# Four graph layers in one program: relation one-hots read from PSUM, two node stages merged in chunks, edge batches written out

## The chip, the cores and the metric

The program runs on one core of one Trainium2 chip. The metric is device time in microseconds (us) of one execution. The engines are called PE (matrix multiplies; its weight loads are listed as PEld), DVE (vector), ACT (scalar activations), POOL (gpsimd) and SP (sync); the last issues plain DMAs, and POOL issues the indirect ones. SBUF and PSUM are the two on-chip memories.

## The reference, cut to what matters

6250 nodes with 256 features and 100,000 edges, sorted by destination, go through four layers; each is `x = x + layer(relu(layernorm(x)), edges)`.

```python
# layer 0: weighted sum of projected rows
support = h @ W0;  x += segment_sum(w[:, None] * support[dst], src) + b0
# layer 1: 16 relations, gated
msg = (h @ W1[r])[src] * norm * sigmoid(h @ g[r])[src];  x += relu(segment_sum(msg, dst))
# layer 2: attention over 4 heads, self loops, one softmax over ALL edges
h2 = h @ W2;  s = a_src . leaky(h2[src]) + a_dst . leaky(h2[dst])
x += segment_sum(h2[src] * softmax(s, axis=0), dst) + b2
# layer 3: attention over 8 heads, softmax per destination
h3 = h @ W3;  e = leaky(a_src . h3[src] + a_dst . h3[dst])
x += relu(segment_sum(h3[src] * softmax_by_dst(e), dst) + b3)
```

## The kernel before, in words

Nodes lie in 49 tiles of 128 (NT = 49), `x` stays in SBUF as 128 x 49 x 256, and so does `agg`, the sums of a layer. Edges are cut into steps of at most 128 edges with one destination tile, and eight steps (G = 8) make a batch; there are 104 batches (NBAT). The stages run one after the other with a barrier between them: `prepare`, `nodes` 0, `scatter_edges`, `finish_scatter`, `nodes` 1, `relation_edges`, `nodes` 2, `attention_edges` 2, `finish_global`, `nodes` 3, `attention_edges` 3, `finish_local`.

**Edge stages.** In each of the four, every engine walks through the 104 batches by `batches` (L82): it writes out the first few batches (two in `scatter_edges`, four in the others), runs a hardware loop (L86) whose body is that many batches, and writes out the last few. Inside the loop, semaphore values and addresses hang on the loop's register. POOL issues one indirect DMA per step: rows of a table are gathered (L801 in `relation_edges`, L963 in both attention stages), or sums are scattered with an add (L732). The order of the rest is given by semaphores. In `scatter_edges` DVE fetches a batch's fields (L661), makes the destination one-hot `S` by one comparison over 128 x 1024 (L664), eight weighted one-hots `M` (L667), eight counts (L671) and the row index (L676 to L681). In `relation_edges` DVE computes an index (L812), fetches the fields (L817), and makes the weighted one-hot `S` of the next batch in two operations over 128 x 1024, a comparison (L821) and a multiplication (L824); PE multiplies `S` with the gathered rows (L864) and DVE adds the product to `agg` (L843). In `attention_edges` DVE weighs the rows (L1160) after ACT's exponential, rescales (L1172, L1174), adds (L1181), and scans for running maxima (L1068 to L1103); its first operation in a loop body is L1157.

**Node stages.** `nodes(layer)` takes the statistics of all 49 tiles (L517), the standard deviation (L466 on ACT), and then per tile: normalise (ACT, L473), transpose (PE, L588), copy to SBUF (ACT L479 where there is attention, DVE L538 else), multiply by the weights (PE, L597), copy out of PSUM (ACT, L503). With attention, DVE multiplies the row with both attention vectors (L565), sums by head (L566) and copies the scores (L570 to L573); for layer 2 it first applies the leaky function (L563). SP stores the row into `head_table` (L443); there are two row buffers, and ACT writes a row only when the store of the tile two before has landed.

**`finish_global`** ends layer 2: some 20 small DVE operations on 128 x 392 scores, with a maximum over partitions on POOL (L1389), exponentials on ACT and a sum over partitions on PE, give the factors `m` and `own` (to L1371). Then five DVE operations over the whole 128 x 12544: `agg *= m` (L1380), `h *= own` (L1381), `h += agg` (L1382), `h += bias` (L1383), `x += h` (L1384), where `h` is `head_table` loaded back in one DMA (L1343) and the bias comes by one behind it (L1344).

## Time and profile before

| | us |
|---|---|
| three runs | 6365.45, 6366.95, 6368.83; median 6366.95 |
| the profiled execution | 6360.82 |
| its span, first to last instruction | 6359.0 |
| busy in the span: PE / DVE / POOL / ACT | 4158.8 (65%) / 3951.9 (62%) / 3773.2 (59%) / 2031.7 (32%) |

The busy shares are averages over twelve stages with different limits, so no engine stands out. The last chain of waits covers only `finish_local`, because the stages are closed by barriers. So each stage has to be read by itself. DMA_INDIRECT records are POOL's share of an indirect DMA (it writes the transfers' descriptors); the transfer follows. "issue" as a releaser means that the profile shows nothing that the engine waited for.

### The profile page before, as it was taken

Reading aid. Unit: us, or ns where it says so; the run is one execution under the profiler, and the core shown is the slowest. Engines: PE = TensorE matmul, PEld = TensorE weight load, DVE = VectorE, ACT = ScalarE, POOL = GpSimd, SP = SyncE. Lnnn points to the kernel's source line nnn. Section 1 sums busy time; section 2 is a strip of 40 time slices with the busy share of each in tenths; the row PEclk is TensorE's granted clock in tenths of the full one; section 3 lists DMA queues with packets and bytes.
Section 4 is the critical chain, followed back from the end, with each engine's and each line's share of the span. In section 5 each row is a group of like instructions: output and inputs, shape, how many; then the busy total and the mean of one; then the engine's idle time right before and its main releaser. Section 6 shows DMA issues by size and latency. Waiting matters only on the chain. (4 is left out here: it accounts for less than half of the span.)

```text
span 6359.0 us, 88176 instructions
## 1 busy us (share of the span) xinstructions
PE 4158.8 (65%) x13609; PEld 2650.1 (42%) x13610; DVE 3951.9 (62%) x13629; ACT 2031.7 (32%) x5887; POOL 3773.2 (59%) x3386
## 2 busy tenths in 40 slices
PE   1645454555509999789888854666666257777774
PEld 0544444444404444333333333444444135555553
DVE  2444444444452222466666677888888879999998
ACT  0322222222202222100000024555555157666663
POOL 2488888888820000377777724777777027777773
PEclk9877777777759999855555567787888587777777
DMA  5767676766673444333333322444444135555553
GB/s 188 167 103 106 103 106 103 106 105 103 103 210 132 145 145 145 124 101 101 101 101 101 101 59 86 112 111 111 111 112 111 54 96 161 157 156 157 161 156 113
DMA packets 492510, 766.84 MB, mean 121 GB/s; under 512 B 69206, under 2 KB 383980, under 8 KB 492262
## 3 DMA queue, kind: packets, MB, share of 16 engines
q0 software_dynamic: 240736, 445.53, 33.1%
q1 hardware_dynamic: 251606, 319.83, 15.6%
q14 instruction: 155, 1.27, 0.1%
q8 instruction: 13, 0.21, 0.0%
HBM read 505.58 MB, written 265.39 MB: 121 GB/s over the span
## 5 line engine op out<-in xcount | busy, mean ns | idle before, releaser
L963 POOL DMA_INDIRECT a_rows<-head_table,a_index x1664 | 1596.7, 960 | 544.9 <-issue 379.3
L732 POOL DMA_INDIRECT sums<-e_sums,e_index x832 | 1309.7, 1574 | 420.4 <-DMA sums<-e_sums,e_index 170.8
L801 POOL DMA_INDIRECT e_rows<-msg_table,e_index x832 | 828.9, 996 | 1088.5 <-DVE e_index L812 836.2
L1286 PE MATMUL a_psum<-a_rows,a_S 128*128 128x272 f32 (+1 forms) x3328 | 1195.9, 518 | 78.1 <-DVE agg L1181 75.9
L864 PE MATMUL e_psum<-e_rows,e_S 128*128 128x256 f32 x1664 | 948.2, 680 | 148.9 <-DMA e_rows<-msg_table,e_index 98.2
L1286 PEld LDWEIGHTS a_psum<-a_rows,a_S 128*128 128x128 f32 x3328 | 806.5, 258 | 290.9 <-DVE agg L1181 122.8
L694 PE MATMUL e_psm<-e_M,e_S 128*128 128x128 f32 x1664 | 384.3, 424 | 758.9 <-DVE e_unused L671 758.9
L1181 DVE TENSOR_TENSOR agg<-agg,a_psum 128x128 f32 (+2 forms) x3328 | 801.1, 284 | 98.8 <-PE a_psum L1286 66.1
L864 PEld LDWEIGHTS e_psum<-e_rows,e_S 128*128 128x128 f32 x1664 | 402.0, 298 | 695.1 <-DMA e_rows<-msg_table,e_index 348.6
L694 PEld LDWEIGHTS e_psm<-e_M,e_S 128*128 128x128 f32 x1664 | 357.0, 326 | 799.4 <-issue 773.1
L608 PE MATMUL n_pm<-agg,n_hT 128*128 128x512 f32 x1568 | 687.3, 596 | 0.0
L843 DVE TENSOR_TENSOR agg<-agg,e_psum 128x128 f32 x1664 | 381.8, 283 | 281.3 <-PE e_psum L864 276.6
L681 DVE TENSOR_TENSOR e_index<-e_off,e_stage 128x8 int32<-128x8 f32 x104 | 17.9, 172 | 835.0 <-DMA sums<-e_sums,e_index 835.0
L991 ACT ACTIVATE a_S<-col_no,a_stage 128x128 f32<-128x128 f32 x1664 | 508.0, 388 | 0.1
L1160 DVE TENSOR_TENSOR a_rows<-a_rows,a_bank_top 128x2048 f32<-128x2048 f32 x208 | 471.8, 2268 | 0.0
L608 PEld LDWEIGHTS n_pm<-agg,n_hT 128*128 128x128 f32 x1568 | 295.2, 191 | 353.0 <-issue 353.0
L466 ACT ACT_TABLE_LOAD x3 | 3.8, 1283 | 1371.0 <-DVE n_var L525 1371.0
L547 DVE TENSOR_TENSOR n_msg<-n_pm,n_gate 128x512 f32<-128x512 f32 x196 | 135.5, 691 | 492.9 <-PE n_pm L608 492.9
L700 PE MATMUL e_psum<-agg,e_SM 128*128 x1664 | 430.1, 417 | 0.1
L713 ACT COPY e_SM<-e_psm 128x512 f32<-128x512 f32 x208 | 121.7, 585 | 925.1 <-PE e_psm L694 925.1
L1269 PE MATMUL a_bank_join<-ident,a_join_up 1*72 1x1 f32 x208 | 35.5, 170 | 561.1 <-DVE a_join_down L1085 561.1
L700 PEld LDWEIGHTS e_psum<-agg,e_SM 128*128 128x128 f32 x1664 | 355.3, 220 | 52.5 <-issue 0.2
(208 smaller groups left out, 5487.6 us busy)
## 6 DMA issues: line engine op xcount, KB each, us to landing
msg_table<-n_msg SPq DMA_DIRECT2D x49, 2048.0 KB, 7.5
e_srow<-src_step SPq DMA_DIRECT2D x104, 512.0 KB
a_loc_row<-loc_step SPq DMA_DIRECT2D x104, 512.0 KB
a_rows<-head_table,a_index POOLq DMA_INDIRECT x1664
sums<-n_zero SPq DMA_DIRECT2D x4, 6400.0 KB, 41.1
f_part<-sums SPq DMA_DIRECT2D x28, 896.0 KB
sums<-e_sums,e_index POOLq DMA_INDIRECT x832
e_rows<-msg_table,e_index POOLq DMA_INDIRECT x832, 2.7
```

The costliest lines, as they stand in the source:

```text
L608: last = nc.tensor.matmul(pm[slot][:, :], hT[:, par, c, :], w[:, c, p * 2 * F:(p + 1) * 2 * F], start=c == 0, stop=c == 1)
L694: last = nc.tensor.matmul(p_sm[half][:, g % 4, :], S[:, u, g, :], M[:, u, g, :], start=True, stop=True)
L700: last = nc.tensor.matmul(p_sum[pair][:, g % 2, :], SM[:, u, g, :], t["agg"][:, bass.ds(tile[g], 1), 0:F].rearrange("p a f -> p (a f)"), s ...
L732: nc.gpsimd.indirect_dma_start(t["sums"][k][:, :], bass.IndirectOffsetOnAxis(ap=index[:, u, g:g + 1], axis=0), sums[:, u, g, :], None, com ...
L801: nc.gpsimd.indirect_dma_start(rows[:, u, g, :], None, t["msg_table"][:, :], bass.IndirectOffsetOnAxis(ap=index[:, u, g:g + 1], axis=0)).t ...
L843: nc.vector.tensor_tensor(row[:, cols], row[:, cols], p_sum[g // 2][:, g % 2, cols], ALU.add).then_inc(added, 1)
L864: last = nc.tensor.matmul(p_sum[g // 2][:, g % 2, :], S[:, u % 2, g, :], rows[:, u, g, :], start=True, stop=True)
L963: nc.gpsimd.indirect_dma_start(rows[:, u, g, 0:F + H], None, t["head_table"][:, :], bass.IndirectOffsetOnAxis(ap=index[:, u, g:g + 1], axi ...
L991: last = nc.scalar.activation(S[:, u, g, :], t["col_no"][:, :], ACT.Abs, bias=stage[:, u, g, LOC:LOC + 1], scale=-1.0)
L1160: nc.vector.tensor_tensor(feats, feats, weight, ALU.mult).then_inc(s["weighed"], 1)
L1181: nc.vector.tensor_tensor(here[:, cols], here[:, cols], p_sum[g % 4][:, cols], ALU.add).then_inc(s["added"], 1)
L1286: nc.tensor.matmul(p_sum[g % 4][:, 0:WL], S[:, u, g, :], rows[:, u, g, 0:WL], start=True, stop=True).then_inc(s["sum_done"], 1)
```

## The change

1. `batches` no longer loops: all batches of all four edge stages are written out for every engine, so addresses and semaphore values are constants (except the destination tile's number, which is still loaded).
2. `relation_edges` copies the column numbers into a PSUM bank once; `S` is made by eight operations of 128 x 128 from there, each comparing and multiplying at once.
3. `nodes` 2 loads layer 2's bias and lets POOL add it to each tile of `x` after that tile has been normalised.
4. `finish_global` and `nodes` 3 become one stage, `middle`. The score part stays. Then `x` is finished in seven chunks of seven tiles (three DVE operations of 128 x 1792; the multiplication of the old rows by `own` goes to POOL), and each chunk's statistics, normalisation, transposes, multiplications and stores follow while DVE is on the next chunk. Layer 3's attention vectors are folded into its weight matrix at the start, 16 more columns, so that the scores come out of the multiplication and the per-tile operations L565 and L566 go. There are four row buffers in place of two, and POOL copies the destination scores.

In the cut diff `load` and the store loop of `middle` are SP's, the folding (which stands behind the sending of the maximum to POOL) and the loop over chunks are DVE's, `scale_old` (128 x 1792, `old_h *= own`) and the copies are POOL's, `take` and what follows is ACT's.

```diff
 def batches(eng, body, unroll):
-    for u in range(unroll):
-        body(0, u)
-    with eng.Fori(1, NBAT // unroll - 1) as it:
+    for it in range(NBAT // unroll):
         for u in range(unroll):
             body(it, u)
-    for u in range(unroll):
-        body(NBAT // unroll - 1, u)
...
+            if attention:
+                @block.gpsimd
+                def _(pool):
+                    pool.wait_ge(bias_in, 16)
+                    for i in range(NT):
+                        pool.wait_ge(normed[i % 2], i // 2 + 1)
+                        last = nc.gpsimd.tensor_tensor(t["x"][:, i, :], t["x"][:, i, :], bias[:, :], ALU.add)
...
-                    nc.vector.tensor_tensor(S[:, u % 2, :, :], stage[:, u % 2, :, LOC].unsqueeze(2).to_broadcast(wide),
-                                            t["col_no"][:, :].unsqueeze(1).to_broadcast(wide), ALU.is_equal).then_inc(staged, 1)
-                    dve.wait_ge(staged, b * 2 + 2)
-                    nc.vector.tensor_tensor(S[:, u % 2, :, :], S[:, u % 2, :, :], stage[:, u % 2, :, W1].unsqueeze(2).to_broadcast(wide),
-                                            ALU.mult).then_inc(made, 1)
+                    for g in range(G):
+                        last = nc.vector.tensor_scalar(S[:, u % 2, g, :], p_col[:, 0:P], stage[:, u % 2, g, LOC:LOC + 1],
+                                                       stage[:, u % 2, g, W1:W1 + 1], ALU.is_equal, ALU.mult)
+                    last.then_inc(made, 1)
...
+def middle(nc, t, ins):
+    TC = 7
+    NC = NT // TC
+    RR = 4
...
+            def _(sp):
+                def load(c):
+                    freed(sp, s["old_used"], c - 1)
+                    sp.dma_start(old_h[:, c % 2, :, :], head_rows[:, chunk(c), 0:F]).then_inc(h_in[c % 2], 16)
...
+                for i in range(NT):
+                    if i % TC == 0 and i // TC + 2 < NC:
+                        load(i // TC + 2)
+                    sp.wait_ge(taken[i % 2], i // 2 + 1)
+                    sp.dma_start(head_rows[:, i, :], row[:, i % RR, 0:F + H]).then_inc(stored[i % RR], 16)
...
+                dve.wait_ge(s["w_in"], 16)
+                dve.wait_ge(s["att_in"], 32)
+                for c in range(2):
+                    link(nc.vector.tensor_tensor(folded[:, :, :], w[:, c, 0:F].unsqueeze(1).to_broadcast([P, 2, F]), att[:, :, :], ALU.mult))
+                    link(nc.vector.reduce_sum(w[:, c, F:W].rearrange("p (k h) -> p k h", k=2), folded[:, :, :].rearrange("p k (h d) -> p k h d", h=H), AX.X))
...
+                for c in range(NC):
+                    some = chunk(c)
+                    feats, xs, st = agg[:, some, 0:F], x[:, some, :], stats[:, c % 2, :, :]
+                    link(nc.vector.tensor_tensor(by_head(feats), by_head(feats), spread(m[:, some, :]), ALU.mult))
+                    link(nc.vector.tensor_tensor(xs, xs, feats, ALU.add))
+                    dve.wait_ge(s["old_scaled"], c + 1)
+                    nc.vector.tensor_tensor(xs, xs, old_h[:, c % 2, :, :], ALU.add).then_inc(s["old_used"], 1)
+                    dve.wait_ge(s["old_used"], c + 1)
+                    for k in range(TC):
+                        nc.vector.bn_stats(st[:, k, :], x[:, c * TC + k, :]).then_inc(s["stat_done"], 1)
...
+                    dve.wait_ge(s["std_ready"], c + 1)
+                    link(nc.vector.reciprocal(rstd[:, some], std[:, :]))
+                    nc.vector.scalar_tensor_tensor(shift[:, some], mean[:, :], -0.5, rstd[:, some], ALU.mult, ALU.mult).then_inc(s["scale_ready"], 1)
...
+                scale_old(0)
+                scale_old(1)
+                for c in range(NC):
+                    for i in range(c * TC, (c + 1) * TC):
+                        pool.wait_ge(taken[i % 2], i // 2 + 1)
+                        nc.gpsimd.tensor_copy(t["dst_score"][:, i, :], row[:, i % RR, F + H:W]).then_inc(s["dst_set"], 1)
+                        if i == c * TC + 3 and c + 2 < NC:
+                            scale_old(c + 2)
...
+                def take(i):
+                    act.wait_ge(prod[i % 2], i // 2 + 1)
+                    if i >= RR:
+                        act.wait_ge(stored[i % RR], 16 * (i // RR))
+                        act.wait_ge(s["dst_set"], i - RR + 1)
+                    nc.scalar.copy(row[:, i % RR, :], pm[i % 2][:, 0:W]).then_inc(taken[i % 2], 1)
...
+                for i in range(NT):
+                    if i % TC == 0:
+                        act.wait_ge(s["var_ready"], i // TC + 1)
+                        nc.scalar.activation(std[:, :], var[:, :], ACT.Sqrt, bias=eps[:, 0:1]).then_inc(s["std_ready"], 1)
+                        act.wait_ge(s["scale_ready"], i // TC + 1)
...
+                    if i >= 1:
+                        copy(i - 1)
+                    if i >= 2:
+                        take(i - 2)
...
         attention_edges(nc, t, ins, 2)
-        finish_global(nc, t, ins)
-        nodes(nc, t, ins, 3)
+        middle(nc, t, ins)
         attention_edges(nc, t, ins, 3)
```

## Rows read from the trace of the kernel before

**Rows 1.** Busy time by stretch (relation, nodes 2, attention 3), with granted clock.
```profile
core 0: us, PE busy (x) PEld busy (x) DVE busy (x) ACT busy (x) POOL busy (x), PEclk, DMA share, GB/s
...
2626.00:3731.00 1105.00, 948.18 (x1664) 402.03 (x1664) 689.26 (x2082) 0.00 (x0) 828.92 (x832) 0.54 0.34 99
3731.00:3879.00 148.00, 80.36 (x294) 52.38 (x294) 122.30 (x352) 59.69 (x149) 0.00 (x0) 0.80 0.14 48
...
5185.60:6306.00 1120.40, 802.60 (x3328) 595.74 (x3328) 1023.58 (x3861) 758.78 (x2289) 795.87 (x833) 0.77 0.52 153
```
**Rows 2.** POOL's groups by line: busy us, mean ns | idle before, releasers.
```profile
L251 POOL DMA_INDIRECT prep_rows<-w_blk,prep_block_of x14 | 13.2, 943 | 4.3 <-issue 4.3
...
L801 POOL DMA_INDIRECT e_rows<-msg_table,e_index x832 | 828.9, 996 | 1088.5 <-DVE e_index L812 836.2 <-issue 251.0 <-PE e_psum L864 1.2
...
L963 POOL DMA_INDIRECT a_rows<-head_table,a_index x832 | 801.4, 963 | 255.6 <-issue 186.4 <-PE a_psum L1286 67.7 <-DVE a_index L1060 1.5
...
L963 POOL DMA_INDIRECT a_rows<-head_table,a_index x832 | 795.3, 956 | 289.3 <-issue 192.9 <-PE a_psum L1286 81.8 <-DVE a_index L1060 14.6
```
**Rows 3.** POOL's indirect DMAs by line: duration ns min/median/max, first and last start.
```profile
L801 POOL DMA_INDIRECT e_rows<-msg_table,e_index x832: 942/946/1973, 2629.0 to 3710.1; - x167
...
L732 POOL DMA_INDIRECT sums<-e_sums,e_index x787: 1542/1542/2083, 260.2 to 1738.5; - x197
...
L732 POOL DMA_INDIRECT sums<-e_sums,e_index x28: 1542/1542/1561, 1742.2 to 1792.1; - x28
```
**Rows 4.** Timeline of scatter, DVE and POOL: start us, us, engine, line [idle before].
```profile
910.16 1.23 DVE L664 TENSOR_TENSOR e_S<-e_stage,col_no 128x1024 f32<-128x1024 f32 x1 [0.20 <-DVE e_stage L661]
...
911.29 1.54 POOL L732 DMA_INDIRECT sums<-e_sums,e_index  x1 [0.31 <-issue]
...
924.99 0.27 DVE L661 COPY e_stage<-edges 128x48 f32 x1 [0.37 <-issue]
925.49 1.22 DVE L664 TENSOR_TENSOR e_S<-e_stage,col_no 128x1024 f32<-128x1024 f32 x1 [0.23 <-DVE e_stage L661]
...
926.07 2.06 POOL L732 DMA_INDIRECT sums<-e_sums,e_index  x1 [0.30 <-issue]
```
**Rows 5.** Waits of DVE in attention 2 (us, times, longest); the queue that fetches instructions.
```profile
DVE a_growth L1157 <- issue: 63.7, 23, 3.2
...
q14 instruction: 155, 1.27, 0.1%
```
**Rows 6.** Timeline from layer 2's end to layer 3's edges: start us, us, engine, line.
```profile
4966.96 0.40 SPq L1343 DMA_DIRECT2D f_h<-head_table  x1
...
4981.53 0.57 DVE L1371 TENSOR_TENSOR f_own<-f_own,f_q 128x392 f32<-128x392 f32 x1
4988.57 13.22 DVE L1380 TENSOR_TENSOR agg<-agg,f_m 128x12544 f32<-128x12544 f32 x1 [6.48 <-DMA f_bias<-in_L_gnn_b]
...
5041.61 13.22 DVE L1384 TENSOR_TENSOR x<-x,f_h 128x12544 f32<-128x12544 f32 x1
...
5056.17 16.11 DVE L517 BATCH_NORM_STATS2 n_stats<-x  x49 [0.24 <-issue]
...
5076.32 1.09 ACT L473 ACTIVATE n_h<-x,n_shift,n_rstd 128x256 f32<-128x256 f32 x2 [0.78 <-DVE n_shift L528]
...
5172.32 0.38 ACT L503 ACTIVATE n_row<-n_pm 128x256 f32<-128x256 f32 x1 [0.54 <-DMA head_table<-n_row]
...
5182.74 0.16 DVE L573 COPY n_row<-n_score 128x8 f32<-128x8 f32 x1
...
5185.77 0.18 DVE L1051 MEMSET a_z<- 128x144 f32 x1 [2.87 <-PEq L65]
```
**Rows 7.** ACT's normalisations of two neighbouring pairs in nodes 0; DVE's and POOL's nearest operations.
```profile
170.72 0.60 ACT L473 ACTIVATE n_h<-x,n_shift,n_rstd 128x256 f32 x1
...
173.34 0.60 ACT L473 ACTIVATE n_h<-x,n_shift,n_rstd 128x256 f32 x1
...
L236 POOL TENSOR_SCALAR_AFFINE_SELECT ident<-ident 128x128 f32<-128x128 f32 x1 | 0.3, 283 | 0.0
```

More of the change, by code:

```diff
@@ L330, in nodes @@
     name = f"n{layer}_"
-    attention = layer >= 2
+    attention = layer == 2
     pairs = R // 2 if layer == 1 else 0
@@ L363, in nodes @@
         if attention:
-            heads = 4 if layer == 2 else H
+            heads = 4
+            bias, bias_in, biased = sb("bias", [P, F]), sem("bias_in"), sem("biased")
             att = sb("att", [P, 2, F])
@@ L373, in nodes @@
         emptied = [sem(f"emptied{i}") for i in range(4)]
[L374 removed]
+        n_weights = {0: 1, 1: 2, 2: 3}[layer]
         def pipeline(eng, first, second):
@@ L421, in _ @@
                 else:
-                    src = ins[weight] if layer != 3 else ins[weight].rearrange("f h d -> f (h d)")
-                    sp.dma_start(w[:, :, :], src.rearrange("(c p) o -> p c o", p=P)).then_inc(weights_in, 16)
+                    sp.dma_start(w[:, :, :], ins[weight].rearrange("(c p) o -> p c o", p=P)).then_inc(weights_in, 16)
                 if layer == 2:
@@ L428, in _ @@
                                      a[0, :, k * 64:(k + 1) * 64].partition_broadcast(P)).then_inc(weights_in, 16)
-                if layer == 3:
-                    for k, n in enumerate(("L3_gnn_att_src", "L3_gnn_att_dst")):
-                        sp.dma_start(att[:, k, :], flat(ins[n]).partition_broadcast(P)).then_inc(weights_in, 16)
+                    sp.dma_start(bias[:, :], ins["L2_gnn_b"].partition_broadcast(P)).then_inc(bias_in, 16)
                 def store(it, par):
@@ L551, in finish @@
                         feats = row[:, par, 0:F]
-                        base = 5 if layer == 2 else 3
-                        k0 = (it * 2 + par) * base + n_links
+                        k0 = (it * 2 + par) * 5 + n_links
                         k = 0
@@ L577, in _ @@
                 if attention:
-                    dve.wait_ge(chain, n_links + NT * (5 if layer == 2 else 3))
+                    dve.wait_ge(chain, n_links + NT * 5)
             @block.tensor
@@ new lines, in copy @@
+                def copy(i):
+                    freed(act, prod[i % 2], i // 2)
+                    act.wait_ge(turned[i % 2], i // 2 + 1)
+                    nc.scalar.copy(hT[:, i % 2, :, :].rearrange("p c n -> p (c n)"), pT[i % 2][:, 0:F]).then_inc(copied[i % 2], 1)
+                for i in range(NT):
[3 more added lines that the diff above has]
+                        act.wait_ge(s["scale_ready"], i // TC + 1)
+                    freed(act, turned[i % 2], i // 2)
+                    nc.scalar.activation(h[:, i % 2, :], t["x"][:, i, :], ACT.Relu, bias=shift[:, i:i + 1], scale=rstd[:, i:i + 1]).then_inc(normed[i % 2], 1)
+                    if i >= 1:
+                        copy(i - 1)
+                    if i >= 2:
+                        take(i - 2)
@@ L1399, in _, with turn @@
+                copy(NT - 1)
+                take(NT - 2)
+                take(NT - 1)
             @block.tensor
             def _(pe):
-                pe.wait_ge(part_ready, 1)
-                nc.tensor.matmul(pz[:, 0:H], t["ones"][:, :], part[:, :], start=True, stop=True).then_inc(z_ready, 1)
+                pe.wait_ge(s["part_ready"], 1)
+                nc.tensor.matmul(pz[:, 0:H], t["ones"][:, :], part[:, :], start=True, stop=True).then_inc(s["z_ready"], 1)
+                def turn(i):
+                    pe.wait_ge(normed[i % 2], i // 2 + 1)
+                    freed(pe, copied[i % 2], i // 2)
+                    for c in range(2):
+                        last = nc.tensor.transpose(pT[i % 2][:, c * P:(c + 1) * P], h[:, i % 2, c * P:(c + 1) * P], t["ident"][:, :])
+                    last.then_inc(turned[i % 2], 1)
@@ new lines, in multiply @@
+                def multiply(i):
+                    pe.wait_ge(copied[i % 2], i // 2 + 1)
+                    freed(pe, taken[i % 2], i // 2)
+                    for c in range(2):
+                        last = nc.tensor.matmul(pm[i % 2][:, 0:W], hT[:, i % 2, c, :], w[:, c, :], start=c == 0, stop=c == 1)
+                    last.then_inc(prod[i % 2], 1)
+                pe.wait_ge(s["folds_set"], 1)
+                turn(0)
+                for i in range(1, NT):
+                    turn(i)
+                    multiply(i - 1)
```

129 lines of the change are left out of this document (81 added, 48 removed).

## The prediction

> **What bounds the kernel now.** I read the page first: no engine is busy for more than two thirds of the span, and the last chain covers only the final stage. Since barriers close the stages, the next view is the busy time by stretch [rows 1], then POOL's groups by line, because POOL issues every gather and scatter. In straight code ahead of the edge stages an indirect DMA costs POOL 0.943 us plus 4.3/14 = 0.31 us to the next [rows 2]. In relation the gap is 251.0/832 = 0.30 us and is put down to nothing but issue; the median record is 0.946 us [rows 2, 3]. So a batch of eight can't take POOL under 8 x 1.248 = 9.98 us, and 104 batches 1038 us. From the first to the last gather relation took 3710.1 + 1.0 - 2629.0 = 1082 us [rows 3]. POOL waits for nobody there: it is the bound. The same holds in the scatter (1.542 + 0.30 us each) and nearly in attention 2. In attention 3 POOL waits for a_psum and a_index too (81.8 and 14.6 us) [rows 2], with DVE busy 1023.58 of 1120.4 us [rows 1]: two engines share the bound.
>
> What is over the floor in relation? The mean record is 996 ns against a median of 946: 832 x 0.050 = 41 us, with single records up to 1973 ns [rows 2, 3]. The timeline of the scatter shows what stretches a record [rows 4]: the one at 926.07 starts inside L664 (925.49 to 926.71) and takes 2.06 us; the one at 911.29 starts where L664 ends (911.39) and takes 1.54. POOL needs something that this DVE operation holds. The second point is why it happens once per loop turn (two batches): at 924.99 DVE waited 0.37 us for issue, the jump back, and that shifts L664 into the record's start. After the loop, in the 28 records of the straight tail, the longest is 1561 ns against 2083 in the loop [rows 3]. In attention 2 the jump costs DVE 63.7/23 = 2.8 us each [rows 5], but POOL has no wait to match, so it is hidden.
>
> Between the edges of layers 2 and 3 the chip works in line: DVE is alone for five whole-array operations, then the statistics, then the tiles [rows 6].
>
> **The change part by part**, against the profiled 6360.8 us (6359.0 span plus 1.8; the median of the runs shown is 6.1 above it, so I add 6 at the end).
>
> Scatter, written out: without the jump L664 should keep the place that it has in the second batch of a turn. 49 stretched records x (2.06 - 1.54) = **-25 us** (50 turns, one of them followed by the tail). Ends: -25, and +28 if L664 falls late in each of the 104 batches (55 more records x 0.52).
>
> Relation, one-hots from PSUM: L821 and L824 go, the only long DVE operations there with two SBUF inputs; L843, which reads one PSUM input, covers most of the time today while records stay at 946 at the median. I take all of the stretch: **-41 us**; the floor allows no more. Other end: the new operations hold POOL as the old did and only the jump's part goes, as in the scatter, 25 turns x 0.52 = -13. The new DVE time costs nothing: two operations go, eight of 128 columns come; DVE is busy 689 of 1105 us [rows 1], under POOL's 9.98 per batch. PE, at a granted clock of 0.54 (close to its lower level, 1.2 GHz), is busy 948.18/104 = 9.1 us per batch: under 9.98, but it is next in line.
>
> Attention 2 and 3, written out: the 2.8 us jumps are hidden by POOL and bring nothing themselves. Stretched records cost 832 x (963 - 946) = 14 and 832 x (956 - 946) = 8 us, POOL's waits beyond 832 x 0.302 = 251 are 4 and 38 us [rows 2]. At best all goes (-17, -45); at worst each batch's fixed rhythm puts a DVE operation on a record's start and they lose what relation loses today (+27, +33). The chain DVE, ACT, DVE per batch is untouched, so I take little: **-5 and -10**.
>
> Instruction fetch: the queue moved 1.27 MB in 155 packets [rows 5]; the written-out code is fetched once in place of turns that fetch again in attention 2. I cost it at nothing because the straight tail keeps POOL's rhythm [rows 3]; the price without that cover is a rival below.
>
> Nodes 2: 49 adds of 128 x 256 on POOL, waiting for the normalisation; nothing else is queued on POOL there, and only the stage's end waits for the last. The trace has no such POOL operation; the nearest row is a one-input POOL operation of 128 columns, 283 ns [rows 7], so about 0.57 us per add. Ends: 0 (beside other work) and 49 x 0.57 = +28 if DVE stands still meanwhile; DVE is busy 122.3 of 148.0 us [rows 1], so it can't hide it. DVE's two-input operations fill under half of a tile: **+10**. SP issues one bias load more ahead of the stores: nothing.
>
> Middle. Before, from the end of L1371 (4982.1) to the next stage's first operation (5185.8): 203.7 us. It holds 6.5 us waiting for the bias behind the 6.3 MB load, five operations of 13.2, 16.1 of statistics, 4.0 to the first normalisation, and 49 tiles in 106.4 us, 2.17 each, where ACT waits for the landed store of the second last row [rows 6]. After:
> - Folding costs about 2 us ahead (its loads wait behind one chunk, not seven; what is queued behind is the subtraction of the maximum, which waits for POOL anyway).
> - Chunk 0 on DVE: 3 x 13.22/7 = 5.7, statistics 16.11/7 = 2.3, scalars 2; POOL must first scale the old rows, 14 x 0.283 = 4.0, beside the first two operations. With mutual blocking 12 us.
> - First standard deviation with its table load: 2.5 of today's 4.0.
> - Seven chunks of seven tiles. In nodes 0, without stores, two tiles take 2.62 us, 1.31 each [rows 7], with the copy on DVE; here ACT copies, and products have 272 columns, so I take 1.65, nearer to that than to 2.17, as four row buffers end the wait for the store. With 1.2 us at each boundary (ACT's root, then DVE's scalars): 7 x (11.55 + 1.2) = 89. DVE's next chunk, 5.7 + 2.3 + 2.5 = 10.5 us, hides under that.
> - Last copies, stores, POOL's copies, barrier: 6.
>
> Sum 111.5: **-92 us**. Ends: pace 2.17 gives 7 x 16.4 = 115 and -66; pace 1.31 leaves DVE's 10.5 per chunk as the bound, 73, and -108. SP's queue: each later chunk's load of 0.9 MB stands ahead of a store, about 3 us at the rate of the 6.3 MB load (issued at 4966.96; DVE, which waits for it and the bias behind it, starts at 4988.57: 21 us) [rows 6]; four buffers, 6.6 us, cover it. Without that, once per chunk, 15 us.
>
> One rule speaks against both POOL additions. The rows show that a POOL record starting inside L664 grows by most of what is left of L664 [rows 4]; no row shows DVE waiting for POOL. The Trainium skill (SBUF — State Buffer, "SBUF: two separate sides") says that DVE and GpSimd share a port pair as an exclusive lock, held for the whole instruction of whichever came first, also for DVE operations with two SBUF inputs. By it, the two POOL additions would cost as in the first rival, 6234.
>
> Sum: -25 - 41 - 5 - 10 + 10 - 92 = -163; 6360.8 - 163 = 6198, plus 6: **6204 us**.
>
> **The rivals.**
> 1. POOL's new operations stop DVE. Nodes 2 then loses 28, not 10; in the middle 4.0 more per chunk make DVE's 14.5 exceed 12.75, 7 x 1.75 = 12. Sum +30: 6234. For it: records stretched by DVE show a shared resource. Against: in the scatter's tail DVE's L671 reads two SBUF inputs beside the records, and none is stretched.
> 2. PSUM one-hots still hold POOL: relation gains 13, 6232. Against: L843's PSUM reads.
> 3. The new rhythm puts L664 on a record's start in every batch: +28 for -25, 6257. Against: the tail.
> 4. Slower: written-out code starves. Each engine must fetch all its code; if a fetch isn't early enough it costs what DVE's jump shows, 2.8 us, and on POOL nothing hides that. One fetch per four batches, 104 in four stages, is 288 us: 6492. It decides from 163/104 = 1.6 us per fetch on. Against: the tail, and attention 2's first four batches, in straight code, with no such wait.
>
> **How the numbers follow.** Forecast 0.72, rivals 0.10, 0.06, 0.07 and 0.05. Range: the best ends (-25 - 41 - 17 - 45 - 108 = -236) give 6131, unlikely together; 6140 to 6270 takes in rivals 1 to 3 and leaves out rival 4 and small tails. A measurement tells 0.2% (13 us) from no change. Faster 0.93: the forecast, rivals 1 to 3, less 0.02 for mixtures of bad ends; same 0.02; slower 0.05, rival 4.
>
> **What would show it.** Scatter and relation records without a second group (max near 1.56 and 1.0 us; 14.78 and 9.98 us per batch); no 2.8 us issue waits of DVE; the end of L1371 to layer 3's edges near 112 us with 1.65 us per tile; nodes 2 near 158 us. I am wrong if relation's mean record stays near 996 ns, if POOL shows issue gaps over 1 us, or if the middle is over 150 us.

## The result, and the profile after

The changed kernel takes 6210.42 us (median of four runs, 6205.09 to 6213.75) against 6367.89 us for the kernel before (four runs on the same chip). The ratio is 0.9754, 95% interval 0.9742 to 0.9765: faster by 2.5%. The forecast was 6204. The profiled execution has a span of 6205.8 us.

First the busy time by stretch of the changed kernel: scatter, relation, nodes 2 (from the last gather of relation to the first of attention 2), the middle stage (likewise, between the attentions), attention 3. The columns are those of [rows 1].

```profile
229.00:1785.00 1556.00, 784.51 (x3302) 691.99 (x3300) 659.78 (x3066) 363.54 (x621) 1302.02 (x832) 0.73 0.72 105
2620.00:3660.00 1040.00, 863.53 (x1659) 385.72 (x1659) 684.89 (x2694) 0.00 (x0) 786.83 (x832) 0.61 0.37 105
3660.00:3847.00 187.00, 98.84 (x300) 62.60 (x300) 157.88 (x371) 60.30 (x152) 40.98 (x51) 0.65 0.13 41
4893.00:5051.20 158.20, 90.92 (x365) 65.36 (x364) 122.24 (x243) 67.05 (x183) 47.44 (x59) 0.79 0.29 89
5051.00:6117.00 1066.00, 768.51 (x3241) 567.88 (x3241) 984.01 (x3743) 743.65 (x2257) 798.19 (x832) 0.77 0.55 161
```

POOL's groups by line of the changed kernel, up to the end of the middle stage (to be held against [rows 2]), and its indirect DMAs by line with minimum, median and maximum (against [rows 3]):

```profile
L733 POOL DMA_INDIRECT sums<-e_sums,e_index x832 | 1302.0, 1565 | 421.0 <-DMA sums<-e_sums,e_index 189.3 <-ACT e_sums L719 169.8 <-issue 61.9
L965 POOL DMA_INDIRECT a_rows<-head_table,a_index x832 | 792.0, 952 | 255.6 <-issue 180.7 <-PE a_psum L1288 73.4 <-DVE a_index L1062 1.5
L803 POOL DMA_INDIRECT e_rows<-msg_table,e_index x832 | 786.9, 946 | 1088.4 <-DVE e_index L814 854.7 <-issue 228.2 <-PE e_psum L866 5.5
L462 POOL TENSOR_TENSOR x<-x,n_bias 128x256 f32<-128x256 f32 x49 | 40.4, 826 | 132.4 <-ACT n_h L477 132.4
L1463 POOL TENSOR_TENSOR m_old_h<-m_old_h,m_own 128x1792 f32<-128x1792 f32 x7 | 24.5, 3500 | 11.0 <-DVE m_own L1430 8.8 <-DMA m_old_h<-head_table 2.2
```

```profile
L733 POOL DMA_INDIRECT sums<-e_sums,e_index x832: 1550/1553/2517, 229.1 to 1783.2; - x167
...
L803 POOL DMA_INDIRECT e_rows<-msg_table,e_index x832: 942/946/1028, 2620.0 to 3659.1; - x167
```

Relation's gathers no longer have a second group: the longest takes 1028 ns where it took 1973. The scatter still has some long records, and its median rose from 1542 to 1553 ns. Stage by stage, edge stages from the start of POOL's first indirect DMA to the end of the last, and what lies between them:

| us | before | after | change | forecast |
|---|---|---|---|---|
| scatter | 1563.2 | 1555.7 | -7.5 | -25 |
| relation | 1082.1 | 1040.1 | -42.0 | -41 |
| nodes 2 | 170.2 | 187.0 | +16.8 | +10 |
| attention 2 | 1055.5 | 1046.2 | -9.3 | -5 |
| middle | 250.9 | 158.0 | -92.9 | -92 |
| attention 3 | 1083.1 | 1065.7 | -17.4 | -10 |
| all the rest | 1154.0 | 1153.2 | -0.8 | 0 |

The changes make -153.1 us, as the spans do (6359.0 to 6205.8); the forecast was -163. Three rows of the table were off by some 7 us or more: the scatter (17.5), attention 3 (7.4) and nodes 2 (6.8). The middle stage, though right as a sum, turns out to be right by two errors.

Nodes 2, groups by line: first DVE's two long operations of the kernel before, then the changed kernel, then two neighbours of the changed kernel's timeline (start, length):

```profile
L565 DVE TENSOR_TENSOR n_weighed<-n_act_h,n_att 128x512 f32<-128x512 f32 x49 | 33.9, 692 | 1.7
...
L563 DVE SCALAR_TENSOR_TENSOR n_act_h<-n_row 128x256 f32<-128x256 f32 x49 | 20.8, 425 | 11.0 <-ACT n_row L503 10.6 <-issue 0.2
```

```profile
L567 DVE TENSOR_TENSOR n_weighed<-n_act_h,n_att 128x512 f32<-128x512 f32 x49 | 47.2, 963 | 1.7
L462 POOL TENSOR_TENSOR x<-x,n_bias 128x256 f32<-128x256 f32 x49 | 40.4, 826 | 132.4 <-ACT n_h L477 132.4
...
L565 DVE SCALAR_TENSOR_TENSOR n_act_h<-n_row 128x256 f32<-128x256 f32 x49 | 26.8, 546 | 8.4 <-ACT n_row L507 4.7 <-issue 3.5
```

```profile
3715.23 0.73 POOL L462 TENSOR_TENSOR x<-x,n_bias 128x256 f32<-128x256 f32 x1 [1.25 <-ACT n_h L477]
3715.26 1.25 DVE L567 TENSOR_TENSOR n_weighed<-n_act_h,n_att 128x512 f32<-128x512 f32 x1
```

The product with the attention vectors took 692 ns before and takes 963. Where it starts just behind POOL's addition (3715.26 against 3715.23) it takes 1.25 us, ending 0.55 us after the addition: what it would have taken alone, 0.69, less 0.14. The two don't share, one waits. The Trainium skill (SBUF — State Buffer, "SBUF: two separate sides") says this of the port pair that DVE and GpSimd share: whoever comes first has it for the whole instruction. The trace agrees: here the addition came first, by 0.03 us.

The timeline of the middle stage shows the same more clearly (changed kernel; ACT's L1502 is the normalisation, L1489 the copy of a finished row):

```profile
4941.16 0.57 DVE L1430 TENSOR_TENSOR m_own<-m_own,m_q 128x392 f32<-128x392 f32 x1
...
4941.82 8.39 POOL L1463 TENSOR_TENSOR m_old_h<-m_old_h,m_own 128x1792 f32<-128x1792 f32 x2 [8.76 <-DVE m_own L1430]
4942.24 4.91 DVE L1436 TENSOR_TENSOR agg<-agg,m_m 128x1792 f32<-128x1792 f32 x1
4947.19 4.91 DVE L1437 TENSOR_TENSOR x<-x,agg 128x1792 f32<-128x1792 f32 x1
4952.13 2.02 DVE L1439 TENSOR_TENSOR x<-x,m_old_h 128x1792 f32<-128x1792 f32 x1
...
4959.61 1.09 ACT L1502 ACTIVATE m_h<-x,m_shift,m_rstd 128x256 f32<-128x256 f32 x2 [0.47 <-DVE m_shift L1452]
...
4965.64 0.60 ACT L1502 ACTIVATE m_h<-x,m_shift,m_rstd 128x256 f32<-128x256 f32 x1
...
4966.78 0.60 ACT L1502 ACTIVATE m_h<-x,m_shift,m_rstd 128x256 f32<-128x256 f32 x1
...
4968.06 0.60 ACT L1502 ACTIVATE m_h<-x,m_shift,m_rstd 128x256 f32<-128x256 f32 x1
...
4968.36 3.25 POOL L1463 TENSOR_TENSOR m_old_h<-m_old_h,m_own 128x1792 f32<-128x1792 f32 x1
...
4968.57 3.06 DVE L1448 SCALAR_TENSOR_TENSOR m_diff<-m_diff 128x7 f32<-128x7 f32 x1
...
5046.00 0.39 ACT L1489 COPY m_row<-m_pm 128x272 f32<-128x272 f32 x1 [0.53 <-PE m_pm L1527]
...
5049.28 0.18 DVE L1053 MEMSET a_z<- 128x144 f32 x1 [13.63 <-PEq L65]
```

The first two of DVE's operations take 4.91 us beside POOL's scaling, the third, alone, 2.02. Later an operation on seven columns, 0.17 us by itself, takes 3.06, until POOL's ends. DVE loses 5.8 us in the first chunk (11.84 for three operations of 2.02) and some 12 in five later ones: there the four kinds of small operations that can meet POOL's take 600 ns in the mean in place of 166, 7 x 4 x 0.44.

### The profile page after: what moved, and what is told of

It reads as the page before. It is cut to its first block and busy times, and to the rows that moved or that the text cites. A ratio compares the mean times of both kernels' runs of the same rounds, so it can differ in the third digit from the quotient of the medians.

```text
span 6205.8 us, 72989 instructions
## 1 busy us (share of the span) xinstructions
PE 4102.0 (66%) x13609; PEld 2656.2 (43%) x13609; DVE 3901.3 (63%) x14117; ACT 2016.1 (32%) x5893; POOL 3803.6 (61%) x3491
## 5 line engine op out<-in xcount | busy, mean ns | idle before, releaser
L803 POOL DMA_INDIRECT e_rows<-msg_table,e_index x832 | 786.9, 946 | 1088.4 <-DVE e_index L814 854.7
L1288 PE MATMUL a_psum<-a_rows,a_S 128*128 128x272 f32 (+1 forms) x3328 | 1216.3, 526 | 69.0 <-DVE agg L1183 67.6
L866 PE MATMUL e_psum<-e_rows,e_S 128*128 128x256 f32 x1664 | 867.1, 637 | 188.0 <-DMA e_rows<-msg_table,e_index 113.8
L1288 PEld LDWEIGHTS a_psum<-a_rows,a_S 128*128 128x128 f32 x3328 | 823.5, 264 | 282.6 <-DVE agg L1183 112.7
L866 PEld LDWEIGHTS e_psum<-e_rows,e_S 128*128 128x128 f32 x1664 | 387.2, 284 | 668.0 <-DMA e_rows<-msg_table,e_index 283.3
L682 DVE TENSOR_TENSOR e_index<-e_off,e_stage 128x8 int32<-128x8 f32 x104 | 18.0, 173 | 853.8 <-DMA sums<-e_sums,e_index 853.7
L843 DVE TENSOR_TENSOR agg<-agg,e_psum 128x128 f32 x1664 | 381.6, 284 | 274.9 <-PE e_psum L866 267.9
L1162 DVE TENSOR_TENSOR a_rows<-a_rows,a_bank_top 128x2048 f32<-128x2048 f32 x208 | 471.8, 2268 | 0.0
L1271 PE MATMUL a_bank_join<-ident,a_join_up 1*72 1x1 f32 x208 | 35.6, 171 | 539.1 <-DVE a_join_down L1087 539.1
```

The lines of the kernel that those rows point to most:

```text
L803: nc.gpsimd.indirect_dma_start(rows[:, u, g, :], None, t["msg_table"][:, :], bass.IndirectOffsetOnAxis(ap=index[:, u, g:g + 1], axis=0)).t ...
L843: nc.vector.tensor_tensor(row[:, cols], row[:, cols], p_sum[g // 2][:, g % 2, cols], ALU.add).then_inc(added, 1)
L866: last = nc.tensor.matmul(p_sum[g // 2][:, g % 2, :], S[:, u % 2, g, :], rows[:, u, g, :], start=True, stop=True)
L1162: nc.vector.tensor_tensor(feats, feats, weight, ALU.mult).then_inc(s["weighed"], 1)
L1288: nc.tensor.matmul(p_sum[g % 4][:, 0:WL], S[:, u, g, :], rows[:, u, g, 0:WL], start=True, stop=True).then_inc(s["sum_done"], 1)
```

## The experiments

Unless said otherwise one profiled execution each; the kernel before took 6359.96 to 6372.70 us beside them. Stages are measured as in the table.

**One-hots alone.** The kernel before with `relation_edges` as changed, loops kept:

```diff
-                    nc.vector.tensor_tensor(S[:, u % 2, :, :], stage[:, u % 2, :, LOC]..., t["col_no"]..., ALU.is_equal)
-                    nc.vector.tensor_tensor(S[:, u % 2, :, :], S[:, u % 2, :, :], stage[:, u % 2, :, W1]..., ALU.mult)
+                    for g in range(G):
+                        last = nc.vector.tensor_scalar(S[:, u % 2, g, :], p_col[:, 0:P], ..., ALU.is_equal, ALU.mult)
```

> The kernel before with the PSUM one-hots of relation alone, loops kept. My theory: the two-input one-hots were the only thing that stretched POOL's gathers there, so relation from first to last gather falls from 1082 to about 1041 us and its mean gather from 996 to 946 ns although the loop's jumps stay; everything else as before, in all about 6326. Rival: half of relation's gain in the changed kernel comes from the written-out code (a steady place of DVE's operations), so with loops relation stays at 1060 to 1069 us, in all about 6345 to 6355.

Relation 1040.6 us, longest gather 1020 ns: the one-hots take the whole stretch away by themselves. Yet the total was 6414.55, 44 us slower than the kernel before beside it. Attention 3, whose code is untouched, rose from 1083.1 to 1188.9 us, and attention 2 fell from 1055.5 to 1046.6. POOL's group in attention 3, DVE's longest wait there, and the queue that fetches instructions in that stretch:

```profile
L964 POOL DMA_INDIRECT a_rows<-head_table,a_index x832 | 793.8, 954 | 396.6 <-PE a_psum L1287 195.0 <-issue 181.5 <-DVE a_index L1061 20.1
```

```profile
DVE a_growth L1158 <- issue: 86.0, 23, 4.6
```

```profile
q14 instruction: 125, 1.02, 0.3%
```

This is the wait that [rows 5] show for attention 2 of the kernel before (63.7 us, 23 times): DVE at the loop's start, once per turn, without its next instruction. In the kernel before the queue moved 124 packets in attention 2 and 10 in attention 3; here 9 and 125. The fetching changed stages, with no edit in either. Only the length of DVE's program ahead of the loops had changed, by 66 instructions.

**A shift and nothing else.** The kernel before with 66 idle memsets of one column each on DVE behind relation, and the same with 116:

```diff
                 dve.wait_ge(zeroed, 2)
+                for k in range(66):
+                    nc.vector.memset(spare[:, k:k + 1], 0.0)
```

> The kernel before, loops and all, with 66 one-column memsets on DVE behind relation's last operation: as many instructions as the PSUM one-hots put into DVE's program ahead of attention 2, and nothing else. Theory (the place of a loop's code decides whether each turn fetches its instructions again, and the one-hots alone only moved the code): attention 2 falls from 1055 to about 1046 us and attention 3 rises from 1083 to about 1189, about 123 instruction packets move from the one to the other, in all about 6460. Rival (the PSUM one-hots or relation's new rhythm disturb attention 3 in another way): both stages stay within 10 us, in all about 6370.

> The same with 116 memsets. Theory: if what counts is where the loop bodies stand against fixed stretches of the program, a shift of 116 instructions lets both loops of DVE fit: few instruction packets in either stage, attention 2 near 1046 and attention 3 near 1083 us, in all about 6360. Rival (any growth of the program ahead of attention 3 costs it): attention 3 near 1189 as with 66.

With 66: 6452.32 us, attention 2 at 1046.7, attention 3 at 1185.4. With 116: 6358.48 us, 1047.5 and 1090.4. POOL's group and the instruction queue in attention 3, first of the shift by 66, then by 116:

```profile
L966 POOL DMA_INDIRECT a_rows<-head_table,a_index x832 | 793.0, 953 | 393.9 <-PE a_psum L1289 189.8 <-issue 184.4 <-DVE a_index L1063 19.8
...
q14 instruction: 125, 1.02, 0.2%
```

```profile
L966 POOL DMA_INDIRECT a_rows<-head_table,a_index x832 | 794.1, 954 | 297.8 <-issue 182.6 <-PE a_psum L1289 96.7 <-DVE a_index L1063 18.6
...
q14 instruction: 10, 0.08, 0.0%
```

So the place of a loop's code decides, and it costs 9 us in attention 2, where DVE is busy for 86% of the stage (kernel before), and some 100 in attention 3, where it is busy for 92%. The Trainium skill (Runtime: NRT & Kernel Launch, "Instruction fetch mechanics") says that a jump to code outside the window of two pages forces a fetch that the engine must wait for. The runs agree in the wait (86.0 us in 23 turns above); how large the window is, none of them shows.

**Written out alone.** The kernel before with the `batches` of the changed one and nothing else.

> The kernel before with all edge batches written out and nothing else changed. My theory: scatter 1563 to about 1555 us, attention 2 1055 to 1046, attention 3 1083 to 1066 (as in the changed kernel: these three gains come from the written-out code alone); relation loses only what the jump caused, 25 turns x 0.52 = 13, 1082 to 1069; in all about 6320. Rival: the jump has no part in relation's stretch, since nearly every record that starts inside the comparison over 1024 columns is stretched, loop or not: relation stays within 5 us of 1082, in all about 6333. Second rival: attention 3's gain of 17 comes from the end of the stage before it, not from its own code: then attention 3 stays near 1083 here.

6363.96 us, 7 less than before. Scatter 1547.7 (-15.5), attention 2 1046.1, attention 3 1074.1; but relation went up by 40.6, to 1122.7, which neither theory had. Attention 3 lies between the theory (1066) and the second rival (1083), and kernels with the same written-out code differ by 11 us there (below), so this doesn't decide between them. The gathers of relation:

```profile
L797 POOL DMA_INDIRECT e_rows<-msg_table,e_index x832: 942/946/1998, 2613.6 to 3735.4; - x167
```

```profile
L797 POOL DMA_INDIRECT e_rows<-msg_table,e_index x832 | 869.5, 1045 | 1088.9 <-DVE e_index L808 859.5 <-issue 226.7 <-PE e_psum L860 2.7
```

Over the records that start inside the two-input comparison (104 here, 105 before), 0.91 us of it is left on average and the record grows by 0.79; before, 0.53 was left and it grew by 0.39. A record seems to need the shared resource some 0.13 us after its start. The straight code has a steady rhythm, and here it is a bad one: the end of each such operation comes later in the record.

**One-hots from SBUF.** The changed kernel, its eight operations reading `col_no` in SBUF:

```diff
-nc.vector.tensor_scalar(S[:, u % 2, g, :], p_col[:, 0:P], ...
+nc.vector.tensor_scalar(S[:, u % 2, g, :], t["col_no"][:, :], ...
```

> The changed kernel with the same eight one-hot operations per batch, but reading the column numbers from SBUF in place of PSUM. Theory A: where the input lies decides; an operation on SBUF alone holds what POOL needs, so gathers that start inside one are stretched: relation between 1050 and 1082 us, mean gather 955 to 996 ns, in all 6220 to 6250. Theory B: only operations with two SBUF tensors as inputs hold it; with one, gathers stay at 946 ns and relation at 1040 us, in all about 6210. For B speak the scatter's weighted one-hots, which read SBUF alone and stretch nearly none of the records that start inside them.

Relation 1043.5 us, 3.4 more than with PSUM; the longest gather grows by a tenth only:

```profile
L803 POOL DMA_INDIRECT e_rows<-msg_table,e_index x832: 942/947/1050, 2620.1 to 3662.7; - x167
```

Theory B, then: it is the second SBUF input, or the length of one operation over 1024 columns, that costs 39 of the 42 us, and PSUM the last 3. In all 6221.85, the rest in attention 3 (1074.8).

The edit doesn't tell the two apart, but the trace of the changed kernel speaks against the length. In its attention stages 372 gathers start with more than 0.2 us left of L1162, which weighs the rows over 2048 columns with one input in SBUF and one in PSUM, and none is stretched. Short operations with two SBUF inputs, such as the rescaling over 128 columns (L1172 before), do stretch gathers. Two SBUF inputs aren't always enough, though: in the scatter 75 records start with some 0.3 us left of L672 (128 columns, two SBUF inputs and a running sum), and none is stretched. All of them start at the very beginning of such an operation; why they escape stays open. One of each (changed kernel):

```profile
4135.59 2.27 DVE L1162 TENSOR_TENSOR a_rows<-a_rows,a_bank_top 128x2048 f32<-128x2048 f32 x1
4135.77 0.95 POOL L965 DMA_INDIRECT a_rows<-head_table,a_index  x1 [0.30 <-PE a_psum L1288]
```

```profile
549.23 0.34 DVE L672 SCALAR_TENSOR_TENSOR e_unused<-e_srow,e_stage,earlier 128x128 f32<-128x128 f32 x1
549.25 1.55 POOL L733 DMA_INDIRECT sums<-e_sums,e_index  x1 [0.30 <-DMA sums<-e_sums,e_index]
```

**Nodes 2 without the addition, and with PSUM inputs.** The first leaves out POOL's 49 additions, so layer 2's bias is missing from its result. The second keeps them, and gives each of DVE's two long operations one PSUM input:

```diff
-step(nc.vector.scalar_tensor_tensor(act_h[:, :], feats, 0.2, feats, ALU.mult, ALU.max))
+step(nc.vector.scalar_tensor_tensor(act_h[:, :], pm[par][:, 0:F], 0.2, feats, ALU.mult, ALU.max))
-step(nc.vector.tensor_tensor(weighed[:, :, :], feats..., att[:, :, :], ALU.mult))
+step(nc.vector.tensor_tensor(weighed[:, :, :], feats..., p_att[:, :, :], ALU.mult))
```

> The changed kernel without POOL's 49 additions in nodes 2 (layer 2's bias is left out of x; its load stays). Theory: the additions cost nodes 2 the whole 16.8 us, by stopping DVE's two-input operations: from the last gather of relation to the first of attention 2 it takes 187.0 us with them and about 170 without, the product with the attention vectors falls from 963 to 692 ns, in all about 6193. Rival: the additions themselves cost the 10 us that I forecast and the rest is the longer set-up of the stage (one load more, its wait): about 177 us, in all about 6200.

> The changed kernel; in nodes 2 the attention vectors lie in a PSUM bank and the leaky operation reads one of its two inputs from the product's bank, so that no long DVE operation there reads two SBUF tensors while POOL adds the bias. Theory (POOL's additions and DVE's two-input operations exclude each other): the two operations come back from 546 and 963 ns to about 425 and 700, POOL's additions from 826 to about 700 ns, and the stretch from the last gather of relation to the first of attention 2 from 187 to 167 to 172 us. Rival (the stage is longer because the two engines use the same memory, wherever the inputs lie): the operations stay above 500 and 900 ns and the stretch at 180 or more.

Without: 166.7 us for nodes 2 (6200.31 in all). With PSUM inputs: 168.8 (6202.51 in all):

```profile
L464 POOL TENSOR_TENSOR x<-x,n_bias 128x256 f32<-128x256 f32 x49 | 35.5, 726 | 120.2 <-ACT n_h L479 120.2
L569 DVE TENSOR_TENSOR n_weighed<-n_act_h,n_p_att 128x512 f32<-128x512 f32 x49 | 33.7, 687 | 1.7
L567 DVE SCALAR_TENSOR_TENSOR n_act_h<-n_pm,n_row 128x256 f32<-128x256 f32 x49 | 20.6, 421 | 9.8 <-ACT n_row L509 9.7
```

All three are back to their own length. The additions cost 187.0 - 166.7 = 20.3 us, and 18.2 of that was mutual blocking. (Against the kernel before the stage grew by 16.8 only: without the additions it is shorter, as it is in the kernel that is only written out, 166.9 against 170.2.) The totals fell by less than the stage did, because attention 3, whose code is untouched, took 1076.7 and 1075.3 us in these two runs and 1077.0 in the next, against 1065.7 in the changed kernel's profile. Why it varies isn't shown, so the stages are compared here and not the totals.

**The middle stage.** The changed kernel; DVE scales chunk 0's old rows, POOL the others from the start of DVE's statistics on, and the small operations read PSUM:

```diff
+                    if c == 0:
+                        link(nc.vector.tensor_tensor(old, old, spread(own[:, some, :]), ALU.mult))
+                    link(nc.vector.tensor_copy(p_stats, st))
-                    link(nc.vector.tensor_tensor(diff[:, :], st[:, :, 1], st[:, :, 4], ALU.subtract))
+                    nc.vector.tensor_tensor(diff[:, :], p_stats[:, :, 1], st[:, :, 4], ALU.subtract)
...
+                    pool.wait_ge(s["old_used"], c)
-                        if i == c * TC + 3 and c + 2 < NC:
+                        if i == c * TC + 4 and c + 2 < NC:
```

> The changed kernel; in the middle stage chunk 0's old rows are scaled by DVE, POOL scales those of later chunks only from the start of DVE's statistics on, and the statistics' small two-input operations read one input from PSUM. Theory (mutual blocking costs the middle stage 3 to 4 us in chunk 0 and up to 3 us in each later chunk): the stretch from the last gather of attention 2 to the first of attention 3 falls from 158 to about 141 us (3.7 less in chunk 0, 7 chunks x 1.9). Rival (later chunks are bound by ACT and PE, so that the blocking is hidden there): only chunk 0's part goes, to about 154 us.

152.5 us, between the two (6210.30 in all). Its timeline has both cases:

```profile
4964.31 3.21 POOL L1474 TENSOR_TENSOR m_old_h<-m_old_h,m_own 128x1792 f32<-128x1792 f32 x1
...
4964.66 4.74 DVE L1439 TENSOR_TENSOR agg<-agg,m_m 128x1792 f32<-128x1792 f32 x1
...
4974.01 3.21 POOL L1474 TENSOR_TENSOR m_old_h<-m_old_h,m_own 128x1792 f32<-128x1792 f32 x1
...
4977.69 2.01 DVE L1439 TENSOR_TENSOR agg<-agg,m_m 128x1792 f32<-128x1792 f32 x1
```

At 4974.01 POOL runs beside the statistics and costs nothing. At 4964.31 it came too late, since in its queue it stands behind the copy of the chunk's fifth row, and DVE's next long operation waited. So the blocking isn't hidden in later chunks; the edit had only moved half of it: three of the six later chunks have the long form.

**Put together.** All of this, POOL's scaling behind the second row, and the scatter's destination one-hots as eight operations from PSUM:

```diff
-nc.vector.tensor_tensor(S[:, u, :, :], stage[:, u, :, LOC]..., t["col_no"]..., ALU.is_equal)
+for g in range(G):
+    nc.vector.tensor_scalar(S[:, u, g, :], p_col[:, 0:P], stage[:, u, g, LOC:LOC + 1], None, ALU.is_equal)
...
-                        if i == c * TC + 4 and c + 2 < NC:
+                        if i == c * TC + 1 and c + 2 < NC:
```

> The changed kernel with what the experiments point to: nodes 2 with the two PSUM inputs (as in e5), the middle stage with chunk 0's old rows on DVE, small operations reading PSUM and POOL's scaling already behind a chunk's second row, so that it falls on DVE's statistics (e6 asked for it behind the fifth row, which ACT reached too late in every other chunk), and the scatter's destination one-hots as eight operations per batch from PSUM. Theory: scatter 1555.7 to about 1546 (no record over 1.6 us left), nodes 2 187 to 169, middle stage 158 to about 144, in all 41 less than the changed kernel: about 6170. Rival for the scatter: its eight PSUM operations delay the batch's chain and POOL waits instead: scatter at 1556 or more, in all 6180 or more. Rival for the middle: ACT and PE are the bound, about 152 as in e6.

6171.05 us (median of five runs, 6170.07 to 6171.67); the ratio to the kernel before is 0.9694, 95% interval 0.9681 to 0.9707, which lies clear of the changed kernel's. Scatter 1547.3, nodes 2 167.4, middle 145.4. The scatter's longest record is now 1690 ns:

```profile
L743 POOL DMA_INDIRECT sums<-e_sums,e_index x832: 1550/1553/1690, 231.8 to 1777.6; - x167
```

Some blocking is left in the middle stage. In four of the later chunks POOL's scaling waited for its load and so still met DVE's first long operation, which took 3.00 to 3.58 us in place of 2.02, 5.0 us together:

```profile
4950.93 3.21 POOL L1484 TENSOR_TENSOR m_old_h<-m_old_h,m_own 128x1792 f32<-128x1792 f32 x1 [2.61 <-DMA m_old_h<-head_table]
...
4952.45 3.58 DVE L1449 TENSOR_TENSOR agg<-agg,m_m 128x1792 f32<-128x1792 f32 x1
```

**Loops back.** The changed kernel, and the one just shown, with the hardware loops of before:

> The changed kernel with the hardware loops back in all four edge stages and everything else kept. By the counts of DVE's instructions ahead of them, both attention loops then stand as well as with the shift of 116. Theory (with PSUM one-hots and well placed loops, writing out is worth only the scatter's jump and little in attention 3): scatter 1563, relation 1040, attention 2 1047, attention 3 1083 to 1090, in all 6218 to 6230. Rival (every loop pays its jumps once more): attention 2 above 1055 or attention 3 above 1100, in all above 6240.

> The same as e9 with the loops back. Theory: the scatter's PSUM one-hots leave nothing that a jump could push onto a record, so scatter is as short as in e9 (within 3 us), the attention loops stand well by the count, and the whole is within 15 us of e9. Rival: the scatter stays near 1563 with loops, and an attention stage refetches its code (plus 100).

The first: 6245.15 us, above the range of the theory and where the rival had it, but not by the rival's stages. The theory held for relation (1039.3), attention 2 (1046.4) and attention 3 (1087.3, 8 instruction packets); the scatter took 1572.3 in place of 1563, because here too each record takes 1553 ns. The second: 6294.39 us, 123 more than written out. Its scatter, 1553.9, is 6.6 longer, not within 3, and attention 3 refetches (123 packets) and takes 1188.3. The count of DVE's instructions in the source had placed both loops well in both kernels: it was right for one and wrong for the other.

**The old node stages beside the new edge stages.** Written-out code and PSUM one-hots, node work as before:

> The changed kernel's edge stages (all batches written out, one-hots of relation from PSUM) with the node work as before: no bias addition in nodes 2, layer 2's end and layer 3's node stage apart. Theory 1 (the parts add up, with one-hots worth 82 us beside written-out code): e2's 6364 less 1122.7 - 1040 is about 6281; the middle stage and the bias together make the rest to 6210, so 93 - 20 = 73 us. Theory 2, on the 11 ns by which each of the scatter's 832 records is longer in the changed kernel: it comes with the new node stages somewhere in the program, not with the edge code, so the median record is 1542 ns here. Rival to 2: it comes with written-out code and PSUM one-hots together, so 1553 here.

6278.76 us; relation 1039.7, scatter 1549.4 with a median record of 1542 ns. The parts add up, and the 11 ns come with the new node stages somewhere in the program. Why a stage that runs later makes the scatter's records longer stays open.

## Why the prediction was right or wrong

The total, 6210 against 6204, is nearer than its terms were, and that is in part luck: the scatter and nodes 2 came out 24.3 us worse than forecast, both attentions 11.7 better.

**Relation, -41: right,** in size and in cause (-42.0; one-hots alone -41.5). The other end, that the jump has a part of 13 us in it, is refuted in its sign: written out without the new one-hots relation grows by 40.6. The prediction took no account of that, and didn't need to, since the two edits came together: the one-hots are worth 42 us with loops and 1122.7 - 1039.7 = 83 in straight code. One reading was off: L843 is busy for 379.9 of the 1082 us before, not for "most of the time". The argument stood all the same, since 302 of the 832 gathers start inside it and none is stretched.

**Scatter, -25: mis-sized, -7.5.** The step "without the jump L664 should keep the place that it has in the second batch of a turn" held for most batches only. DVE can end a batch, and begin the next, only when scatters of the batch before have landed (L682 waits for them 102 times, up to 10.1 us), that time varies, and 0.1 us decides whether a record is stretched [rows 4]: 19 records still start inside the comparison and are stretched, some by up to 0.96 us. Time above the median record fell from 26.7 to 9.9 us (summed over the trace), a gain of 16.8; 832 x 11 ns = 9.2 were given back by the longer records, which no row could have told.

**Attention 2, -5, and 3, -10: sizes near** (-9.3, -17.4), the reason for the first wrong. "The 2.8 us jumps are hidden by POOL and bring nothing themselves" fails: a loop that doesn't refetch takes 1047.5 us too, so the 9 us are the refetch. It doesn't show as a wait of POOL, whose idle time is 255.6 us in both kernels; it shows in the gathers, 801.4 us of busy time before and 792.0 after. Of the 13.3 us by which the loop's gathers are stretched before, 10.0 lie in the first two of a turn's four batches, behind the jump: the late DVE operations fell on the starts of records. The prediction had that price (14 us of stretched records) but didn't tie it to the jumps. In attention 3 the kernels with written-out code lie between 1065.7 and 1077.0 us, loops that don't refetch between 1083.1 and 1090.4: a gain of 6 to 25; this pair shows 17.4. It lies in POOL's waits for a_psum (81.8 to 64.2) and a_index (14.6 to 7.0), while the gathers grew by 2.9 us.

**Nodes 2, +10: mis-sized, +16.8.** The step "DVE's two-input operations fill under half of a tile" put the odds of a meeting too low, and the addition takes 726 ns by itself, not 0.57 us: 49 of them are 35.6 us, and DVE's two operations lost 49 x (271 + 121 ns) = 19.2 us, over half of that. The mechanism is that of the first rival, which had +28.

**Middle, -92: right as a sum, by two errors.** From the end of `own`'s last operation (4941.73) to layer 3's first (5049.28) it took 107.5 us; 111.5 were forecast, of which 2 for the folding, which lies ahead of this stretch (it cost about 3: the stretch gained 203.7 - 107.5 = 96.2, the whole 92.9). By terms: 17.9 us to the first normalisation (14.5 forecast), 86.4 for the seven chunks (89), 3.3 behind them (6). The pace of a tile was taken as 1.65 us and is 1.1 to 1.3 where nothing blocks (normalisations start at 4965.64, 4966.78 and 4968.06); the first rival's blocking, taken as 2 us in chunk 0 only, cost 5.8 there and up to 3 us in each of five later chunks. Taking most of it away gave 12.6 (158.0 to 145.4), near the rival's 12. So rival 1's mechanism is real in both places, and its total, 6234, was missed because the tiles were faster and nodes 2 lost 20 us, not 28. The prediction's sign of being wrong, a middle over 150 us, is meant for the stretch that took 107.5; the 158.0 of the table holds the score part too.

**The other rivals.** Rival 2 (PSUM one-hots hold POOL) is refuted by the longest gather, 1028 ns. Rival 3 (the comparison on a record's start in every batch) didn't come in the scatter, but it is what written-out code does to relation without the new one-hots. Rival 4 (written-out code starves) is refuted: the queues of instructions moved more than before, but in the edge stages POOL's longest wait for issue is 1.4 us (attention 3), and DVE's 2.7, once in each of the last three with a memset of `agg`, as before. (The prediction's sign, issue gaps of POOL over 1 us, came by that 1.4; but the kernel before has one of 1.7 in the same stage, so it tells nothing of the change.) The two queues on the page of the changed kernel:

```profile
q14 instruction: 292, 2.39, 0.1%
q8 instruction: 106, 1.74, 0.1%
```

Rival 4 had the direction reversed: it was the loops whose code came too late.

What was said against rival 1, "DVE's L671 reads two SBUF inputs beside the records, and none is stretched", was weak in the trace before: when a record starts inside L671, only 0.11 us of it is left on average, less than the 0.13 that a record can stand. The 75 records of the changed kernel show that L671 spares them with more left, too. But that is a row on records and on this one operation; rival 1 was on POOL's own operations, and those do stop DVE.

## What to carry to other kernels

POOL's own operations on SBUF and DVE operations with two SBUF inputs excluded one another here, and a POOL record that writes descriptors is held up by most such DVE operations (not by L671). Give the DVE operation one PSUM input, or one input, and place POOL's work beside one-input operations. Where POOL's rhythm is the bound, look at where long DVE operations fall on its records, since any edit (a loop written out, too) moves them. And when untouched code gets slower, look at the instruction queue and at the waits for issue at the loop's first instruction before looking for a mechanism: 66 idle instructions ahead of a loop cost 80 us here.

## What the runs showed of the hardware that was not expected

- A hardware loop costs by its place: the same body runs with some 10 instruction packets in a stage or with some 5 in every turn, and attention 3 takes 1083 to 1090 or 1185 to 1189 us accordingly. Counting the source's instructions didn't predict it reliably.
- A DVE operation on seven columns took 3.06 us because a POOL operation on 1792 columns had begun 0.2 us before.
- The scatter's median record takes 1542 or 1543 ns in the six kernels with the old node stages (the one before among them) and 1553 or 1554 in all that hold the new ones, though the stage's own instructions are the same. Gathers of 946 ns don't change.
